# A normalized adjacency product with layer norm: row sums out of the product, far tiles summed on ScalarE, split products from row block 9 on

## The chip, the cores and the metric

One core of a Trainium2 chip. The metric is the device time of one execution in microseconds (us): the median of several runs on the same chip.

## What is computed

x is 8192 × 128, adj 8192 × 8192 (256 MB in f32, most entries zero, but treated as dense), the weight 128 × 128.

```
deg = jnp.sum(adj, axis=1)
d = deg ** (-0.5)
d = jnp.where(jnp.isinf(d), 0.0, d)
adj_norm = d[:, None] * adj * d[None, :]
out = adj_norm @ (x @ weight) + bias
x = _layernorm(x + out, axis=-1)      # eps 1e-5
```

The scale of a column j is known only when the whole row j has been summed, so a product with column block j has to wait until row block j has been read.

## The kernel before

The matrix is cut into 16 × 16 tiles of 512 × 512, 1 MB each, transposed by the host so that the contracted index lies on the 128 partitions (four blocks of 512 columns, 2048 numbers a partition). Row block i is "turn" i.

**First pass.** SP loads the 16 tiles of each row block in turn (line 321), each into a slot of SBUF that is free again when its last reader is done. VectorE adds all 16 into `sums` (line 365, 15 adds a row block), folds the 2048 columns to 512 (lines 370 and 375), and TensorE turns the fold into the row sums by a product with ones (line 574). Then the row chain: ScalarE copies the degree out of PSUM (482), POOL raises it to −0.5 (443), VectorE replaces infinities (332, 335), ScalarE scales the four blocks of x·W (486). Tiles left of the diagonal (j < i) are multiplied at once, since their columns' scales are known. Tiles on the diagonal and up to three or four columns right of it wait in SBUF for their column's scale; they are the "released" products of later row blocks. All tiles further right are only summed, and loaded again in the second pass. A plain product is four f32 matmuls of 128 × 512, issued as 8 instructions (line 593).

**Second pass and ending.** 67 tiles are loaded again. These, and the last column's products of rows 11 to 15, are split: ScalarE rounds half a tile to fp32r (`tile_hi`, line 471), VectorE subtracts it from the tile (`tile_lo`, line 353), and TensorE makes three fp32r products for each block of columns (lines 608, 609, 612), hi·lo, hi·hi and lo·hi, six instructions a half tile, with three halves in flight. The factors are split in the same way (461, 341). Partial results of rows 0 to 10 are parked in DRAM between the passes. Each finished row block goes through its last steps, at least four products apart: `whole_t` (386, 390), four transposes (627), the residual with x + bias (401; x + bias is formed by POOL in 448), squares (516), variance (412), power (452), shift (419), scaling (528) and store (532), each in a fixed round behind the last product.

**What sets the order.** Each engine runs its list in program order; a wait holds up all that is behind it on that engine. The ending's order comes from rounds:

```
WHOLE, TURN_BACK, RESIDUAL, SQUARES, VARIANCE, SHIFT, STORE = 1, 2, 3, 4, 5, 6, 7
APART = 4
last_steps_from.append(max(done, last_steps_from[-1] + APART) if e else done)
```

Of the kernel before, what the change touches and what calls it, by code (L numbers as in the profile page):

```python
# [5 lines left out]
def normalized_adjacency_layernorm(nc, adj_t, x, x_t, weight, bias, parked, out):  # L6

# [18 lines left out]
    ACT = mybir.ActivationFunctionType  # L26

# [9 lines left out]
    BAND = 3  # L37
    RING = 6
    LEAD = 6
    PIECES = 2  # L40
    PK = KB // PIECES
    IN_FLIGHT = 3
    BANKS = 6

    SCALED_IN_SLOT = CELLS // (KB * C)
    PIECE_SLOTS = 2 * IN_FLIGHT // PIECES  # L50
    OWN, LENT_BY_SCALED = "own", "scaled"
    PLACES = [(0, NT - 1), (OWN, NT), (1, NT - 1), (2, NT - 1), (LENT_BY_SCALED, NT - SCALED_IN_SLOT)]
    assert len(PLACES) == BAND + 2 and PIECE_SLOTS == 3

    def finds_a_place(row, col):
        return col - row == BAND + 1 and col < PLACES[row % (BAND + 2)][1]

    def waiting_columns(row):
        return [j for j in range(NT - 1, row - 1, -1) if j - row <= BAND or finds_a_place(row, j)]

    def load_order(row):


        lead = min(LEAD, row)
        only_summed = [j for j in range(NT - 1, row, -1) if j not in waiting_columns(row)]
        waiting = waiting_columns(row)
        at_once = list(range(row - 1, -1, -1))
        return only_summed + at_once[:lead] + waiting + at_once[lead:]

    def at_once(row):  # L70
        return list(range(row - 1, -1, -1))

    def waited_for(col):
        return [i for i in range(col + 1) if col in waiting_columns(i)]

    def held_back(row):

        return 0 if row < 6 else 1 if row < 12 else 2

    FIRST_DONE = min(i for i in range(NT) if len(waiting_columns(i)) == NT - i)  # L80
    PARKED = FIRST_DONE
    TURNS = NT + PARKED

    def row_of(turn):


        return turn if turn < NT else NT + PARKED - 1 - turn

    def second_columns(turn):
        row = row_of(turn)  # L90
        return [j for j in range(row, NT) if j not in waiting_columns(row)]

    def is_split(turn, col):
        return turn >= NT or (col == NT - 1 and turn >= FIRST_DONE)


    products = []
    for i in range(NT):
        products += [(i, j) for j in at_once(i)]
        products += [(k, i) for k in waited_for(i)]  # L100
    for t in range(NT, TURNS):
        products += [(t, j) for j in second_columns(t)]
    plain_no = {p: n for n, p in enumerate([p for p in products if not is_split(*p)])}
    split_products = [p for p in products if is_split(*p)]
    split_no = {p: n for n, p in enumerate(split_products)}
# [6 lines left out]
    band_slot = [RING + d * (d + 1) // 2 for d in range(BAND + 1)]  # L112
    FIRST_PLACE = RING + (BAND + 1) * (BAND + 2) // 2
    SLOTS = FIRST_PLACE + len(PLACES)

    factor_no = {j: n for n, j in enumerate(dict.fromkeys(j for _, j in split_products))}
    takes_first = {j: [p for p in split_products if p[1] == j][0] for j in factor_no}
    FACTORS = len(factor_no)
    FACTORS_IN_SLOT = CELLS // (2 * KB * C)

    ADDS = NT - 1 + 2

    def adds_through(row, position):


        return row * ADDS + max(position, 1)

    loads, slot_of, load_count = [], {}, {}  # L130
    uses, free_after, last_in_slot = [0] * SLOTS, [(0, 0, 0)] * SLOTS, [None] * SLOTS

    def load(turn, col, slot, adds):
        uses[slot] += 1
        loads.append((turn, col, slot, free_after[slot]))
        slot_of[turn, col], load_count[turn, col] = slot, uses[slot]
        free_after[slot] = (adds, plain_no.get((turn, col), -1) + 1, PIECES * (split_no.get((turn, col), -1) + 1))
        if turn < NT:
            last_in_slot[slot] = (turn, col)

    second_pass = [(t, j) for t in range(NT, TURNS) for j in second_columns(t)]
    second_slots = []
    passing = 0
    for t in range(NT):
        for pos, j in enumerate(load_order(t)):
            if finds_a_place(t, j):
                load(t, j, FIRST_PLACE + t % (BAND + 2), adds_through(t, pos))
            elif 0 <= j - t <= BAND:
                load(t, j, band_slot[j - t] + t % (j - t + 1), adds_through(t, pos))
            else:  # L150
                load(t, j, passing % RING, adds_through(t, pos))
                passing += 1
            if j == t:

                for dist in range(NT - t, BAND + 1):
                    second_slots.append(band_slot[dist] + (t - 1 - dist) % (dist + 1))
                    load(*second_pass[len(second_slots) - 1], second_slots[-1], 0)
    second_slots += [slot_of[k, NT - 1] for k in waited_for(NT - 1)]
    for n in range(BAND * (BAND + 1) // 2, len(second_pass)):
        load(*second_pass[n], second_slots[n % len(second_slots)], 0)  # L160

    WHOLE, TURN_BACK, RESIDUAL, SQUARES, VARIANCE, SHIFT, STORE = 1, 2, 3, 4, 5, 6, 7
    APART = 4
    last_steps_from = []
    for e in range(NT):
        done = split_no[last_of[FIRST_DONE + e]]
        last_steps_from.append(max(done, last_steps_from[-1] + APART) if e else done)  # L170

    def now(step, n):

        return [e for e in range(NT) if last_steps_from[e] + step == n]

    ROUNDS = last_steps_from[-1] + STORE + 1

    with ExitStack() as ctx:
# [8 lines left out]

        with nc.sbuf_tensor("scaled_as_tiles", [P, NT // SCALED_IN_SLOT, CELLS], f32) as scaled_as_tiles:
            pass
        scaled = sb("scaled", [P, NT * KB, C])  # L190
        sums = sb("sums", [P, CELLS])
        folded = sb("folded", [P, TILE])
        tiles_waiting = sb("tiles_waiting", [P, FIRST_PLACE - RING + 1, CELLS])
        with nc.sbuf_tensor("pieces_as_tiles", [P, PIECE_SLOTS, CELLS], f32) as pieces_as_tiles:
            pass
        tile_hi = sb("tile_hi", [P, IN_FLIGHT, PK * TILE], f32r)
        tile_lo = sb("tile_lo", [P, IN_FLIGHT, PK * TILE], f32r)
        park_out = sb("park_out", [P, TILE])
        xt_in = sb("xt_in", [P, TILE])
# [26 lines left out]
        def in_slot(slot):  # L226
            if slot < RING:
                return tiles_passing[:, slot, :]
# [446 lines left out]
```

## Time and profile before

| | |
|---|---|
| time, median of 3 runs | 1058.92 us (1057.84 to 1058.98) |
| the profiled execution: span, first to last instruction | 1056.0 us |
| TensorE busy | 910.1 us (86%), 2656 instructions |
| VectorE busy | 806.8 us (76%) |
| ScalarE busy | 242.8 us (23%) |
| POOL busy | 76.7 us (7%) |
| moved by DMA | 357.70 MB, mean 339 GB/s |
| plain products, split products | 184, 72 |
| tile loads of 1 MB | 323 |

The page gives no time of the profiled execution other than its span; the three runs' times take in what lies around it. A busy TensorE is not TensorE at its peak, as the ends of matmuls are modelled; its pace is best read from starts in order of time or from the chain of waits.

### The profile page before, as it was taken

The page shows a single profiled execution, that of the slowest core. Times are in us where ns is not written, and L with a number is a line of the kernel's source. Part 1 is how long each engine was busy: PE and PEld are TensorE (multiplying, and loading weights), DVE is VectorE, ACT ScalarE, POOL GpSimd, SP SyncE. Part 2 cuts the span into 40 slices and gives each one's busy share as a digit, 9 for nine tenths or more (in the row PEclk, how much of TensorE's full clock was granted, in tenths as well). Part 3 has the DMA queues.
Part 4 walks back from the last instruction along what each step waited for, and adds up shares of the span by engine and source line. Part 5 has one row for each costly group of instructions (what it writes and reads, how often), then busy time and mean ns, then how long its engine had stood idle before and what let it go on. Part 6 is the DMA issues. An engine that isn't in the chain of part 4 may idle for free.

```text
span 1056.0 us, 8016 instructions
## 1 busy us (share of the span) xinstructions
PE 910.1 (86%) x2656; PEld 481.3 (46%) x2656; DVE 806.8 (76%) x654; ACT 242.8 (23%) x455; POOL 76.7 (7%) x54
## 2 busy tenths in 40 slices
PE   0044484878999999999999999999999999999996
PEld 0022232334444444444444444444445766666674
DVE  6898998988988877776665646556275999999995
ACT  0000000000000000000000000000003888888885
POOL 0000000010000000000000000001000222222220
PEclk9986786989999999999999999999999999999998
DMA  9999999999999999888887869698493999999950
GB/s 380 421 422 421 421 421 421 421 421 421 420 385 418 393 339 378 323 325 304 305 312 257 321 249 333 209 369 312 196 369 107 346 346 349 380 363 365 385 201 20
DMA packets 69208, 357.70 MB, mean 339 GB/s; under 512 B 6320, under 2 KB 22960, under 8 KB 27824
## 3 DMA queue, kind: packets, MB, share of 16 engines
q1 hardware_dynamic: 48960, 342.97, 83.3%
q10 hardware_dynamic: 20208, 14.22, 4.1%
q8 instruction: 21, 0.34, 0.1%
q14 instruction: 19, 0.16, 0.1%
HBM read 350.09 MB, written 7.08 MB: 338 GB/s over the span
## 4 chain that ended last, share of the span: by engine, by line
PE 66%; DMA 12%; DVE 9%; ACT 6%; issue 5%; POOL 2%; SPq 0%; ACTq 0%; POOLq 0%; DVEq 0%
PE acc L593 57%; DMA tiles_waiting<-adj_t 9%; DVE tile_lo L353 4%; PE acc L612 2%; DVE sums L365 2%; ACT tile_hi L471 2%; PE acc L608 2%; PE acc L609 2%; PE turned L574 2%; ACT sums L528 2%; DMA out<-sums 1%; ACT folded L516 1%; POOL d L443 1%; DMA tiles_passing<-adj_t 1%; PE turned L562 1%
## 5 line engine op out<-in xcount | busy, mean ns | idle before, releaser
L593 PE MATMUL acc<-tiles_passing,scaled 128*128 128x512 f32 x960 | 421.8, 598 | 15.9 <-DMA tiles_passing<-adj_t 15.9
L365 DVE TENSOR_TENSOR sums<-sums,tiles_passing 128x2048 f32<-128x2048 f32 x155 | 355.3, 2292 | 79.0 <-DMA tiles_passing<-adj_t 72.1
L593 PEld LDWEIGHTS acc<-tiles_passing,scaled 128*128 128x128 f32 x960 | 182.2, 192 | 236.8 <-issue 220.6
L593 PE MATMUL acc<-tiles_waiting,scaled 128*128 128x512 f32 x448 | 204.6, 616 | 21.2 <-ACT scaled L486 21.2
L365 DVE TENSOR_TENSOR sums<-sums,tiles_waiting 128x2048 f32<-128x2048 f32 x61 | 139.8, 2292 | 59.3 <-DMA tiles_waiting<-adj_t 58.1
L353 DVE TENSOR_TENSOR tile_lo<-tiles_waiting,tile_hi 128x1024 fp32r<-128x1024 f32 x144 | 172.8, 1242 | 13.9 <-ACT tile_hi L471 13.9
L471 ACT ACTIVATE tile_hi<-tiles_waiting 128x1024 fp32r<-128x1024 f32 x144 | 146.9, 1053 | 27.7 <-PE acc L612 25.0
L593 PEld LDWEIGHTS acc<-tiles_waiting,scaled 128*128 128x128 f32 x448 | 88.3, 198 | 132.0 <-issue 132.0
L608 PE MATMUL acc<-tile_hi,factors 128*128 128x512 f32 x288 | 116.7, 405 | 7.1 <-ACT tile_hi L471 2.7
L609 PE MATMUL acc<-tile_hi,factors 128*128 128x512 f32 x288 | 114.0, 396 | 0.0
L482 ACT ACTIVATE degree<-turned 128x4 f32<-128x4 f32 x16 | 2.8, 174 | 470.3 <-PE turned L574 470.3
L612 PE MATMUL acc<-tile_lo,factors 128*128 128x512 f32 x288 | 96.3, 415 | 4.7 <-DVE tile_lo L353 4.0
L574 PE MATMUL turned<-ones,folded 128*128 128x1 f32 x128 | 19.1, 271 | 77.5 <-DVE folded L375 77.5
L443 POOL TENSOR_TENSOR d<-degree,minus_half 128x4 f32<-128x4 f32 x16 | 25.3, 1580 | 775.7 <-ACT degree L482 775.7
L608 PEld LDWEIGHTS acc<-tile_hi,factors 128*128 128x128 f32 x288 | 54.1, 188 | 28.3 <-issue 13.0
L365 DVE TENSOR_TENSOR sums<-tiles_passing 128x2048 f32<-128x2048 f32 x16 | 36.7, 2292 | 37.9 <-DMA tiles_passing<-adj_t 37.9
L612 PEld LDWEIGHTS acc<-tile_lo,factors 128*128 128x128 f32 x288 | 49.5, 188 | 33.9 <-DVE tile_lo L353 25.9
L609 PEld LDWEIGHTS acc<-tile_hi,factors 128*128 128x128 f32 x288 | 54.2, 188 | 11.4
L574 PEld LDWEIGHTS turned<-ones,folded 128*128 128x128 f32 x128 | 19.8, 227 | 86.4 <-DVE folded L375 81.1
L479 ACT ACTIVATE scaled<-turned 128x512 f32<-128x512 f32 x16 | 9.6, 598 | 207.2 <-PE turned L562 207.2
L452 POOL TENSOR_TENSOR rstd<-variance,minus_half 128x4 f32<-128x4 f32 x16 | 28.3, 1767 | 193.1 <-DVE variance L412 193.1
L593 PE MATMUL acc<-pieces_as_tiles,scaled 128*128 128x512 f32 x56 | 27.6, 639 | 5.2 <-ACT scaled L486 5.2
(38 smaller groups left out, 309.1 us busy)
## 6 DMA issues: line engine op xcount, KB each, us to landing
tiles_passing<-adj_t SPq DMA_DIRECT2D x187, 1024.0 KB, 7.9
tiles_waiting<-adj_t SPq DMA_DIRECT2D x128, 1024.0 KB, 7.5
pieces_as_tiles<-adj_t SPq DMA_DIRECT2D x7, 1024.0 KB, 14.4
xt_in<-x_t SPq DMA_DIRECT2D x16, 256.0 KB, 9.2
sums<-x ACTq DMA_DIRECT2D x16, 256.0 KB, 6.8
out<-sums ACTq DMA_DIRECT2D x16, 256.0 KB, 6.9
parked<-park_out ACTq DMA_DIRECT2D x11, 256.0 KB, 7.1
xt_in<-parked ACTq DMA_DIRECT2D x11, 256.0 KB, 7.5
```

Source lines behind the costliest of these rows:

```text
L353: nc.vector.tensor_tensor(tile_lo[:, m % IN_FLIGHT, :], tile(t, j)[:, span], tile_hi[:, m % IN_FLIGHT, :].bitcast(f32), ALU.subtract).then ...
L365: nc.vector.tensor_tensor(sums[:, :], before, tile(i, order[pos]), ALU.add).then_inc(added, 1)
L443: nc.gpsimd.tensor_tensor(d[:, i, :], degree[:, i, :], minus_half[:, :], ALU.pow).then_inc(powered, 1)
L452: nc.gpsimd.tensor_tensor(rstd[:, e % 2, :], variance[:, e % 2, :], minus_half[:, :], ALU.pow).then_inc(rstd_ready, 1)
L471: nc.scalar.activation(tile_hi[:, m % IN_FLIGHT, :], tile(t, j)[:, span], ACT.Copy).then_inc(hi_ready, 1)
L516: nc.scalar.activation(squares[:, k, :], z[:, b, k, :], ACT.Square, bias=minus_mean[:, b, k:k + 1], accum_out=square_sum[:, b, k:k + 1]).t ...
L528: nc.scalar.activation(z[:, b, k, :], z[:, b, k, :], ACT.Identity, bias=shift[:, b, k:k + 1], scale=rstd[:, b, k:k + 1]).then_inc(y_ready, 1)
L574: last = nc.tensor.matmul(degree_ps[:, i % 2, m:m + 1], folded[:, m * P:(m + 1) * P], ones[:, :], start=True, stop=True)
L593: mm = nc.tensor.matmul(acc[t % BANKS][:, :], scaled[:, j * KB + k, :], tile(t, j)[:, k * TILE:(k + 1) * TILE], start=(first and k == 0), ...
L608: nc.tensor.matmul(bank, lo, moving, start=(first and q == 0 and k == 0), stop=False)
L609: nc.tensor.matmul(bank, hi, moving, start=False, stop=False)
L612: mm = nc.tensor.matmul(bank, factors[:, factor_no[j], 0, q * PK + k, :], tile_lo[:, m % IN_FLIGHT, k * TILE:(k + 1) * TILE], start=False, ...
```

## The change

- The weight is centred (each row less its mean) and its first column set to one, so that x·W gives the row sum of x in column 0; column 0 of the factor is then set to 1 (`save_xw`). So row 0 of each accumulator gets the plain row sums of every tile multiplied. The means of the layer norm come from `total`, and the 127 other columns are centred already.
- VectorE adds only the waiting tiles, and one tile that fits no pair. After the fold, row 0 of the accumulator is added to row 0 of `folded`, once product (i, i−1) is done.
- Far tiles come from a second copy of the matrix in natural order (`adj_n`), four or two tiles' columns for 128 or 256 rows a load, and ScalarE sums them by an ACTIVATE with an accumulator. VectorE adds the parts to the degree (`add_parts`).
- Every product with column block 2 or later from step 9 on is split, in whole tiles: three buffers `tile_hi` of 2048 columns, `tile_lo` in the place of the tile itself.
- One list, `step(i)`, orders the work of all engines. Step i begins with x·W of block i, one product (HEAD), then the row chain of block i−1 with six products in between (MID), then the products it released and the rest, with the sums of row i spread among them. Loads are issued in the order of use, each into the slot that came free first.
- 7 accumulators, one bank for x·W, degree and transposes; x + bias moves from POOL to VectorE; `store` comes in round 9, not 7; rows and outputs lie as (t p k), four consecutive rows a partition.

```
-    BAND = 3
-    RING = 6
...
-    IN_FLIGHT = 3
-    BANKS = 6
...
+    BANKS = 7
+    OWN = 13
+    HI = 3
+    HEAD, MID = 1, 6
+    SPLIT_FROM = 9
+    PLAIN = 2
+    AHEAD = 1
+    REACH = [4, 4, 4, 4, 4, 3, 3, 3, 3, 3, 3, 3, 3, 2, 1, 0]
...
+    def step(i):
+
+        lower = [("product", i, j) for j in range(i)] if i < NT else [("product", t, j) for t, j in second]
+        ready = [item for item in lower if item[2] != i - 1]
+        head, mid = ready[:HEAD], ready[HEAD:HEAD + MID]
+        rest = [item for item in lower if item not in head + mid]
+        upper = []
+        if i < NT:
+            upper = [("far", i, n) for n in range(len(far_by_rows(i)[0]))] + [("sum", i, j) for j in summed(i)]
+        items = [("xw", i, 0)] if i < NT else []
+        items += head + ([("save", i, 0)] if i < NT else [])
+        if i == 0:
+            return items + upper
+        chain = [("fold", i - 1, 0), ("parts", i - 1, 0), ("guard", i - 1, 0), ("scale", i - 1, 0)]
+        chain += [("factor", i - 1, 0)] if i >= SPLIT_FROM and i > PLAIN else []
+        between = spread(chain, mid) if mid else chain
+        released = [("product", k, i - 1) for k in waited_for(i - 1)]
...
-    WHOLE, TURN_BACK, RESIDUAL, SQUARES, VARIANCE, SHIFT, STORE = 1, 2, 3, 4, 5, 6, 7
+    WHOLE, TURN_BACK, RESIDUAL, SQUARES, VARIANCE, SHIFT, STORE = 1, 2, 3, 5, 7, 8, 9
...
+                if what == "product":
+                    n = product_no[t, j]
...
+                    got += [("fetch", *p) for p in products[n + AHEAD:n + AHEAD + 1]]
...
+                    sp.dma_start(tiles[slot][:, :].rearrange("p (k c) -> p k c", k=blocks),
+                                 adj_n[t, j0 // 4, :, k0:k0 + blocks, at]).then_inc(tile_loaded[slot], 16)
+                else:
+                    sp.dma_start(tiles[slot][:, :].rearrange("p (k r) -> p k r", k=KB),
+                                 adj_t[row_of(t), j]).then_inc(tile_loaded[slot], 16)
...
+                if i >= 1:
+                    dve.wait_ge(added, base + 2)
+                    wait_product(dve, i, i - 1)
+                    nc.vector.tensor_tensor(folded[0:1, :], folded[0:1, :], acc[i % BANKS][0:1, :], ALU.add
+                                            ).then_inc(added, 1)
+
+            def add_parts(i):
+
+                dve.wait_ge(degree_product, i + 1)
...
+            def rest_of_tile(t, j):
+
+                n = split_no[t, j]
+                dve.wait_ge(hi_ready, n + 1)
+                wait_loaded(dve, (t, j))
+                nc.vector.tensor_tensor(tile_lo[slot_of[t, j]][:, :], tile(t, j), tile_hi[n % HI][:, :].bitcast(f32),
+                                        ALU.subtract).then_inc(lo_ready, 1)
...
+                nc.vector.tensor_tensor(x_in[:, b], x_in[:, b], bias_in[:, None, :].to_broadcast([P, KB, C]),
+                                        ALU.add).then_inc(xb_ready, 1)
+                dve.wait_ge(turned_back, e + 1)
                 dve.wait_ge(xb_ready, e + 1)
...
                 if e >= 2:
                     dve.wait_ge(y_stored[b], 16 * (e // 2))
+                    dve.wait_ge(variance_ready, e - 1)
...
+            def round_tile(t, j):
+
+                n = split_no[t, j]
+                wait_loaded(act, (t, j))
+                if n >= HI:
+                    wait_product(act, *split[n - HI])
+                elif n in lent_to:
+                    act.wait_ge(multiplied, lent_to[n])
+                nc.scalar.activation(tile_hi[n % HI][:, :], tile(t, j), ACT.Copy).then_inc(hi_ready, 1)
...
+                for k in range(blocks):
+                    last = nc.scalar.activation(rows[:, k, :], rows[:, k, :], ACT.Copy,
+                                                accum_out=parts[:, i % 2, parts_of(i).index(j0), k0 + k:k0 + k + 1])
...
+                for k in range(KB):
+                    lo, hi = (factors[:, j, part, k, :] for part in (0, 1))
+                    columns = slice(k * TILE, (k + 1) * TILE)
+                    nc.tensor.matmul(bank, lo, tile_hi[n % HI][:, columns], start=(first and k == 0), stop=False,
+                                     skip_group_check=again)
+                    nc.tensor.matmul(bank, hi, tile_hi[n % HI][:, columns], start=False, stop=False,
+                                     skip_group_check=again)
+                    if k == 0:
+                        pe.wait_ge(lo_ready, n + 1)
+                    mm = nc.tensor.matmul(bank, hi, tile_lo[slot][:, columns], start=False,
+                                          stop=(last and k == KB - 1), skip_group_check=again)
```

## Rows read from the trace of the kernel before

**Rows 1.** The page, part 1: engine, busy us (share of the span) and instructions.

```profile
PE 910.1 (86%) x2656; PEld 481.3 (46%) x2656; DVE 806.8 (76%) x654; ACT 242.8 (23%) x455; POOL 76.7 (7%) x54
```

**Rows 2.** Stretches: from:to, length, busy us of PE, PEld, DVE, ACT, POOL, clock, DMA share, GB/s.

```profile
125.00:166.00 41.00, 25.66 (x64) 12.50 (x64) 36.50 (x20) 2.05 (x6) 2.36 (x1) 0.79 1.01 420
...
238.00:279.00 41.00, 37.85 (x97) 17.55 (x97) 36.43 (x20) 2.65 (x7) 1.01 (x1) 0.96 1.02 421
...
689.00:756.00 67.00, 67.00 (x170) 30.65 (x169) 36.56 (x19) 2.63 (x8) 2.69 (x1) 1.00 0.74 274
...
860.00:920.00 60.00, 56.74 (x230) 39.69 (x229) 55.93 (x96) 51.84 (x96) 13.34 (x8) 1.00 1.00 361
```

**Rows 3.** Chain of waits in order of time: start us, us, what.

```profile
255.60 0.80 PE turned L574 x8
...
259.54 19.10 PE acc L593 x40
278.64 0.89 PE turned L562 x8
279.53 17.17 PE acc L593 x40
...
386.13 0.79 PE turned L574 x8
...
800.34 0.79 PE turned L574 x8
```

**Rows 4.** POOL in order of time: start us, us, operation.

```profile
827.39 1.39 POOL L452 TENSOR_TENSOR rstd<-variance,minus_half 128x4 f32<-128x4 f32 x1 [18.68 <-DVE variance L412]
...
1002.80 1.93 POOL L452 TENSOR_TENSOR rstd<-variance,minus_half 128x4 f32<-128x4 f32 x1 [9.33 <-DVE variance L412]
```

**Rows 5.** TensorE in order of time, the last products and transposes.

```profile
1041.80 0.63 PE L612 MATMUL acc<-tile_lo,factors 128*128 128x512 f32 x2
...
1043.20 0.63 PE L612 MATMUL acc<-tile_lo,factors 128*128 128x512 f32 x2
...
1046.02 0.66 PE L627 MATMUL turned<-ident,whole_t 128*128 128x128 f32 x4 [0.79 <-DVE whole_t L390]
```

**Rows 6.** Groups by line and shape: count | busy us, mean ns | idle before.

```profile
L365 DVE TENSOR_TENSOR sums<-sums,tiles_passing 128x2048 f32<-128x2048 f32 x155 | 355.3, 2292 | 79.0 <-DMA tiles_passing<-adj_t 72.1
...
L353 DVE TENSOR_TENSOR tile_lo<-tiles_waiting,tile_hi 128x1024 fp32r<-128x1024 f32 x144 | 172.8, 1242 | 13.9 <-ACT tile_hi L471 13.9
L471 ACT ACTIVATE tile_hi<-tiles_waiting 128x1024 fp32r<-128x1024 f32 x144 | 146.9, 1053 | 27.7 <-PE acc L612 25.0 <-ACT sums L528 2.6
...
L370 DVE TENSOR_TENSOR sums<-sums 128x1024 f32<-128x1024 f32 x16 | 19.6, 1225 | 0.5
...
L401 DVE SCALAR_TENSOR_TENSOR sums<-turned,d,sums 128x128 f32<-128x128 f32 x64 | 18.6, 342 | 1.4 <-PE turned L627 0.8 <-DMA out<-sums 0.5
...
L419 DVE TENSOR_TENSOR shift<-minus_mean,rstd 128x4 f32<-128x4 f32 x16 | 15.7, 979 | 1.1 <-POOL rstd L452 1.1
L516 ACT ACTIVATION_READ_ACCUMULATOR folded<-sums,minus_mean 128x1 f32 x64 | 12.0, 187 | 0.0
...
L390 DVE TENSOR_TENSOR whole_t<-acc,xt_in 128x512 f32<-128x512 f32 x11 | 7.5, 686 | 1.8 <-PE acc L612 1.8
L461 ACT ACTIVATE factors<-scaled 128x512 fp32r<-128x512 f32 x11 | 6.8, 622 | 5.6 <-PE acc L593 4.0 <-ACT sums L528 1.0 <-issue 0.5
```

**Rows 7.** VectorE in order of time, the last row block.

```profile
1045.27 0.69 DVE L390 TENSOR_TENSOR whole_t<-acc,xt_in 128x512 f32<-128x512 f32 x1 [1.82 <-PE acc L612]
...
1051.32 0.16 DVE L419 TENSOR_TENSOR shift<-minus_mean,rstd 128x4 f32<-128x4 f32 x1 [1.13 <-POOL rstd L452]
```

**Rows 8.** The stores of out, from issue to landing.

```profile
DMA to landing us min/median/max: 2.3/6.9/14.1
```

More of the change, by code:

```diff
@@ L58, in waiting_columns @@
[L58 to L71, printed above, removed]
@@ L93, in is_split @@
[L93 to L105, printed above, removed]
+    BANKS = 7
@@ new lines, in parts_of, with waited_for, spread @@
+    def parts_of(i):
+        return sorted({j0 for j0, _, _, _ in far_by_rows(i)[0]})
+    FIRST_DONE = min(i for i in range(NT) if not far(i))
+    TURNS = NT + FIRST_DONE
+    def row_of(turn):
+        return turn if turn < NT else 0 if turn == NT else TURNS - turn
+    def waited_for(j):
+        return [i for i in range(j + 1) if j in waiting(i)]
+    second = [(t, j) for t in range(NT, TURNS) for j in far(row_of(t))]
+    def spread(body, extra):
+        out, put = [], 0
+        for n, item in enumerate(body):
+            want = len(extra) * (n + 1) // len(body)
+            out += extra[put:want] + [item]
+            put = max(put, want)
+        return out + extra[put:]
@@ new lines, in lent_until @@
+    def lent_until(slot):
+        if slot < HI:
+            return place["fetch", split[slot][0], split[slot][1]]
+        if slot >= HI + OWN:
+            return place["xw", 2 * (slot - HI - OWN), 0]
+        return len(order)
+    loads, slot_of, load_count = [], {}, {}
+    uses, free_at, free_after, lent_to = [0] * SLOTS, [-1] * SLOTS, [None] * SLOTS, {}
+    for n, (what, t, j) in enumerate(order):
+        if what == "far":
+            key, until, after = ("far", t, j), n, ("far", far_no[t, j] + 1)
+        elif what == "sum" and j in far(t):
+            key, until, after = (t, j), n + 1, ("sum", added_by(t, j))
+        elif what == "sum" or (what == "fetch" and (t >= NT or j < t)):
+            key, until, after = (t, j), place["product", t, j], ("product", product_no[t, j] + 1)
+        elif what == "xw":
+            loads.append(("x", t, 0, None))
+            continue
+        else:
+            continue
+        fits = [s for s in range(SLOTS) if lent_until(s) > until
+                and (after[0] == "product" or HI <= s < HI + OWN)]
+        slot = min(fits, key=lambda s: (free_at[s], lent_until(s)))
+        loads.append((key, t, j, free_after[slot]))
+        uses[slot] += 1
+        slot_of[key], load_count[key] = slot, uses[slot]
+        free_at[slot], free_after[slot] = until, after
+        if after[0] == "product":
+            lent_to[slot] = after[1]
@@ L166, in normalized_adjacency_layernorm @@
+    ending = [(t, j) for what, t, j in steps[NT] if what == "product"]
+    ending_no = {p: n for n, p in enumerate(ending)}
+    WHOLE, TURN_BACK, RESIDUAL, SQUARES, VARIANCE, SHIFT, STORE = 1, 2, 3, 5, 7, 8, 9
     APART = 4
@@ L464, in round_piece @@
[L464 to L472 removed]
+                nc.scalar.activation(factors[:, j, 1], scaled[:, j, 0], ACT.Copy).then_inc(factor_hi_ready, 1)
@@ L645, in _ @@
+            for n, items in enumerate(rounds()):
+                for what, t, j in items:
+                    if what == "parts":
+                        degrees(t)
+                    elif what == "product":
+                        multiply(t, j)
                 for e in now(TURN_BACK, n):
```

670 lines of the change are left out of this document (373 added, 297 removed).

## The prediction

> **What bounds the kernel now.** I read the busy shares first, then the stretches, then the chain of waits, then single rows. TensorE is busy 910 us of a span of 1056.0, VectorE 807 [rows 1]. The stretches show three regimes [rows 2]. Up to about 240 us the DMA engines are full at 420 GB/s and TensorE works 25.7 us of 41, at a mean granted clock of 0.79 (a mixture of the levels 1.2 and 2.4 GHz): a row block of 16 tiles costs 41 us, whatever the engines do. From 259.5 to 808 us the chain of waits is TensorE alone [rows 3]: 5 products (40 instructions) in 17.17 us, so 3.43 us a plain product, and 0.89 + 0.80 us a row block for x·W and the degree. The last 250 us are the split products; there VectorE is busy 93% and the pace of one finished row block (four products) is 13.5 us: 13 periods between two POOL rows at 827.39 and 1002.80 [rows 4], 3.37 us a product, though TensorE alone could do a half product every 1.40 us (1041.80 to 1043.20), 2.80 a product [rows 5].
>
> A difference of 0.2% (2.1 us) is about what a measurement of this kernel can tell from none. The profiled execution's span is 1056.0 us; the median of the runs is 1058.92, so 2.9 us lie around the span, and I add them at the end.
>
> **The change, part by part.** I counted instructions by following the planner's loops of the diff.
>
> *Loads.* 329 tile loads take the place of 323 (73 instead of 67 in the second pass). Six more at 41/16 = 2.5 us make 15 us of DMA, all in the second pass, where TensorE needs 2.80 us a tile against 2.5: cost 0; without that cover 15 us. The first stage keeps 16 loads a row block, so 41 us.
>
> *VectorE in the first pass.* Lower tiles are no longer added: their row sums come out of the product's row 0, through the ones column. Adds of 2.29 us fall from 240 to 54 (5, 4, 5, 4, ... 1, 0 a row block) [rows 6]. Where DMA or TensorE is the bound this alone gives nothing; it makes room for the splitting. 66 far loads (80 ACTIVATE instructions, as a load of two columns takes two) go to ScalarE. None is in the trace at 2048 columns: 512 columns take 622 ns and 1024 take 1053, so 0.84 ns a column and 1.92 us for 2048, plus 0.19 for the accumulator read: 2.1 us. At most ten of them a row block is 21 of 41 us, beside the DMA: 0. Bounds: 1.7 us by the columns alone, 2.3 as two halves with one read; neither changes anything, as ten times 2.3 is still under 41.
>
> *Plain into split products.* Before: 1472 instructions of line 593 / 8 = 184 plain, 72 split. After: 80 plain, 176 split (12, 12, 13, 14, 15, 16, 17 in steps 9 to 15, 77 in the end). 104 × (3.43 − 2.80) = −65.5 us on TensorE, all behind row block 9, where it is the bound. The price is on the others: one ScalarE rounding of 1.92 us and one VectorE subtraction of 2.29 us (a tensor_tensor of the same width as the add; two halves took 1.24 each) for each split product.
>
> *Up to the degree of row block 8.* Before it stands at 386.1 us. Now 69 products lie ahead of it instead of 65 (all of steps 0 to 8, and three of step 9), but x columns and DMA keep their pace. The degree of block 5 comes three products later, at about 261 instead of 255.6; then 35 plain and one split product with three x·W and degrees: 120 + 2.8 + 5 = 128 us, where DMA alone wants 123. So 261 + 128 + 3 (the wait of block 5 for its factors, 3.2 us in the trace) = 392 us.
>
> *Steps 9 to 15.* TensorE needs, with 1.7 us for x·W and degree: 42.2, 42.2, 45.0, 47.8, 50.6, 53.4, 56.2, together 337. VectorE: split products and adds together 16, 15, 17, 17, 17, 17, 17 times 2.29, plus 3.8 for the row chain (1.23 for the fold of 1024 columns, 0.69 for each of three operations of 512 columns, by the row of whole_t, and 0.17 for each of three small ones): 40.4, 38.2, then 42.7. But its order is fixed, and "parts" waits for the degree product, which stands behind x·W and three products on TensorE: 0.89 + 3.43 + 3.43 + 2.80 + 0.80 = 11.3 us after the last product of the block. Ahead of it VectorE has 0.69 (third fold) + 2.29 (one tile) and, being behind when it is the bound, about 1.3 more: it stands still for 7 us. Everything queued behind (the tiles of the next products, then the adds) is late by that. So a step costs max(TensorE, VectorE + 7): 47.4, 45.2, 49.7, 49.7, 50.6, 53.4, 56.2 = 352. The row chain itself, 4.0 us from degree to scaled factors [rows 3] and some 4 us of other queued work, stands beside four products of 2.80: hidden, and 3 to 5 us a step if not. From step 12 on 14 tile slots hold 10 waiting tiles; a slot is freed only three products (8.4 us) ahead of its next use against about 5 us of landing and queueing: I take 1.3 us for each of three steps, 4 together; bounds 0 and 15. Degree of block 15: 392 + 352 + 4 = 748 us, before 800.3.
>
> *The ending.* 74 of 77 products stand behind that degree. VectorE's work a finished row block: 4 × 2.29, whole_t 0.69, the addition of bias and x 0.69 (moved here from POOL), four residuals 1.2 to 1.7 (L401 and its accumulator read), 0.17 for the first column, 0.16 variance, 0.16 shift: 12.3 to 12.8. The shift takes 0.16 us at the end of the trace, where POOL stands still, but 0.98 in the mean [rows 6, 7], as POOL's addition ran beside it; that addition is gone. TensorE: 4 × 2.80 + 0.6 for the transposes = 11.8. Of today's 13.5 VectorE is busy 93%, 12.6, and loses 0.9 in waits; I keep that loss: 12.3 + 0.9 = 13.2. Fourteen such periods, 185 us, and 18 products without one at 2.9, 52 us. Then the last block's chain, 10.8 us from the last product (about 1045.2) to the end, unchanged. 748 + 185 + 52 + 11 = 996 us of span.
>
> The sum: 996 + 3 = 999, rounded to **998 us**, 5.8% below the median.
>
> One rule speaks against this. In the trace a wait of 3.2 us of TensorE at 256.4 is followed by 19.10 us for five products instead of 17.17 [rows 3]: 1.9 us lost after the wait has ended; the ending's small waits (under 1 us) leave the granted clock at 1.00 [rows 2]. The Trainium skill, page "TensorE: Matmul & The Clock Gate", section "HAM oscillation — how this bites in real kernels", says that a matmul kernel that waits between bursts falls back to the slow clock, and pays for it again at each burst. By that rule the steps 9 to 15 would be dearer than my sum; the second rival prices it from the rows.
>
> **The rivals.**
> 1. *TensorE stays the bound throughout.* VectorE's standstill is made up by running three tiles ahead. For it: in the ending buffers of three halves sufficed for 3.37 us a product. Against: VectorE has 41 us of work for 42 of TensorE, nothing to make it up with. 392 + 336 + 74 × 2.80 + 10 + 11 + 3 = 959 us.
> 2. *A wait in the place of the one removed.* If ScalarE's fixed order (scale, then two roundings, then the factor) leaves TensorE without work for 3 us in each step, a step loses 3 + 1.9 by the row above, 7 × 4.9 = 34 us: 1033 us. The same size comes from the ending: the store is issued in round 9 and the residual two row blocks on wants its buffer in round 11, some 6.8 us later, while a store of out lands in 6.9 us in the median and 14.1 at worst [rows 8]; 2.5 us × 14 = 35. For it: this is two rounds, before it was four. Against: x and out now move in pieces of 2 KB instead of 512 B.
> 3. *The loads don't keep their form.* Tiles now name four runs of 512 numbers. Were they moved in smaller packets at the 361 GB/s of the stretch with many small packets [rows 2], the first 246 us would take 421/361 as long, 41 more: 1040 us.
> 4. *Slower than before: the rounding chain sets the pace.* Whole tiles instead of halves, one fetch ahead, and two engines in fixed order: if rounding and subtraction stand one behind the other (1.92 + 2.29 = 4.2 us a product), 99 × 1.4 + 74 × 1.0 = 213 us more: about 1210. It decides from 0.35 us a split product above my mean of 3.2. For it: already today VectorE waits for tile_hi and TensorE for tile_lo in the ending. Against: three buffers of whole tiles let them overlap, and today's three halves give 3.37.
>
> **How the numbers follow.** Forecast (970 to 1025) 0.65; rival 1 0.12; rival 2 0.12; rival 3 0.02; rival 4 0.09, of which a little ends near 1056. Faster 0.88, same 0.03, slower 0.09. For 8 in 10 the range reaches over most of rivals 1 and 2: 962 to 1044.
>
> **What would show it.** In the changed profile: degrees near 392 us (block 8) and 748 (block 15); the first six row blocks at 41 us each with DMA at 420 GB/s; split products at 1.4 us for six instructions where nothing is waited for; VectorE idle about 7 us before "parts" in steps 9 to 15; a period of about 13.2 us in the ending with a shift of 0.16 us; the granted clock 1.00 from 280 us on. It is wrong if TensorE waits for tile_hi or tile_lo by more than 0.4 us a product, if a load waits for a slot for long from step 9 on, or if the degree of block 8 is late already.

## The result, and the profile after

The changed kernel takes 1027.86 us in the median (1024.51 to 1028.58), the kernel before on the same chip 1058.38: a ratio of 0.9707, 95% interval 0.9691 to 0.9723. It is 2.9% faster; 5.8% was forecast, 998 us in a range of 962 to 1044. The time lies in the range, but half of the gain is missing, and the parts below show where.

The page of the changed kernel, its span and busy times:

```profile
span 1026.7 us, 8717 instructions
...
PE 838.7 (82%) x3072; PEld 556.1 (54%) x3072; DVE 617.3 (60%) x561; ACT 562.4 (55%) x671; POOL 74.8 (7%) x38
```

TensorE has 71 us less to do than in [rows 1], VectorE 189 less, and ScalarE more than twice as much. Yet the span falls by 29 us only: no engine is at its limit throughout. The stretches (columns as in [rows 2]):

```profile
134.00:175.00 41.00, 25.20 (x67) 11.74 (x66) 12.42 (x12) 17.37 (x23) 1.01 (x1) 0.79 1.01 421
216.00:260.00 44.00, 36.10 (x90) 16.45 (x89) 12.13 (x11) 14.45 (x23) 1.01 (x1) 0.90 0.96 374
260.00:300.00 40.00, 38.75 (x100) 17.74 (x99) 7.42 (x8) 14.76 (x25) 1.01 (x1) 0.98 0.97 379
392.00:490.00 98.00, 88.11 (x349) 61.45 (x348) 75.12 (x46) 59.80 (x59) 5.99 (x2) 1.00 0.95 359
490.00:592.00 102.00, 96.69 (x398) 70.80 (x397) 84.30 (x49) 57.33 (x45) 5.99 (x2) 1.00 0.89 344
592.00:762.00 170.00, 168.26 (x713) 128.82 (x711) 136.26 (x80) 109.55 (x79) 7.00 (x3) 1.00 0.92 352
820.00:880.00 60.00, 51.85 (x223) 38.72 (x221) 48.90 (x69) 46.05 (x67) 11.91 (x4) 1.00 0.94 343
```

Three things are to be seen. From 134 to 175 us the DMA is full at 421 GB/s, as in [rows 2]; from 216 to 300 it is not, 374 and 379, where the kernel before had 421 from 238 to 279. In the first pass from 392 us TensorE is busy 88.1 of 98 us, then 96.7 of 102, then 168.3 of 170: it stands 17 us in all. In the ending it is busy 51.9 of 60 us, VectorE 48.9: both stand, at a granted clock of 1.00. Between 300 and 1000 us the clock fell once, at 904 us; what went before it is shown with rival 2 below.

POOL's powers date the row chain (the degree product of block 8 ends at 406.2 us, that of block 15 at 762.9) and the ending's periods:

```profile
406.38 3.00 POOL L552 TENSOR_TENSOR d<-degree,minus_half 128x4 f32<-128x4 f32 x1 [41.65 <-DVE degree L439]
...
763.09 2.99 POOL L552 TENSOR_TENSOR d<-degree,minus_half 128x4 f32<-128x4 f32 x1 [50.92 <-DVE degree L439]
...
799.63 2.98 POOL L560 TENSOR_TENSOR rstd<-variance,minus_half 128x4 f32<-128x4 f32 x1 [32.96 <-DVE variance L507]
...
842.09 2.98 POOL L560 TENSOR_TENSOR rstd<-variance,minus_half 128x4 f32<-128x4 f32 x1 [11.09 <-DVE variance L507]
...
985.68 2.98 POOL L560 TENSOR_TENSOR rstd<-variance,minus_half 128x4 f32<-128x4 f32 x1 [9.02 <-DVE variance L507]
```

| stretch | forecast | measured |
|---|---|---|
| to the degree of block 8 | 392 | 406 |
| from there to the degree of block 15 | 356 | 357 |
| ending, with the last chain | 248 | 264 |
| span | 996 | 1026.7 |

("Degree" is the end of the degree product; the power starts 0.2 us later.) The period of the ending is (985.68 − 799.63) / 13 = 14.3 us in the mean, mostly 14.1, against 13.5 before [rows 4] and 13.2 in the forecast. Groups of the changed kernel, with the new forms:

```profile
L469 DVE TENSOR_TENSOR tile_lo<-tile,tile_hi 128x2048 fp32r<-128x2048 f32 x169 | 383.9, 2289 | 88.9 <-ACT tile_hi L603 88.5 <-DVE total L536 0.4
L603 ACT ACTIVATE tile_hi<-tile 128x2048 fp32r<-128x2048 f32 x169 | 319.0, 1911 | 114.1 <-PE acc L778 71.6 <-DMA tile<-adj_t 33.0 <-ACT sums L682 6.2
...
L611 ACT ACTIVATE tile<-tile 128x2048 f32<-128x2048 f32 x52 | 98.6, 1897 | 7.1 <-DMA tile<-adj_n 7.1
...
L560 POOL TENSOR_TENSOR rstd<-variance,minus_half 128x4 f32<-128x4 f32 x16 | 43.7, 2732 | 211.7 <-DVE variance L507 211.7
...
L514 DVE TENSOR_TENSOR shift<-total,rstd 128x4 f32<-128x4 f32 x16 | 2.6, 162 | 13.1 <-POOL rstd L560 13.1
```

The rounding of a whole tile takes 1.91 us (1.92 from the slope of two rows), the subtraction 2.29, the shift 0.16: all as forecast. The power of rstd takes 2.7 us in the mean and 2.98 in most periods. It took 1.39 to 1.93 before [rows 4], where the shift took 0.98 [rows 6]: what the shift gained the power lost, and in a worse place. Two instructions of TensorE three apart in the list, in a stretch without waits:

```profile
506.55 0.39 PE L778 MATMUL acc<-tile_lo,factors 128*128 128x512 f32 x1
...
507.23 0.39 PE L778 MATMUL acc<-tile_lo,factors 128*128 128x512 f32 x1
```

0.68 us for three, so 2.72 us for the twelve of a split product, a little under the 2.80 of [rows 5].

### The profile page after: what moved, and what is told of

Same layout as the page of the kernel before. It is cut to its first block and busy times, and to the rows that moved or that the text cites. A ratio compares the mean times of both kernels' runs of the same rounds, so it can differ in the third digit from the quotient of the medians.

```text
span 1026.7 us, 8717 instructions
## 1 busy us (share of the span) xinstructions
PE 838.7 (82%) x3072; PEld 556.1 (54%) x3072; DVE 617.3 (60%) x561; ACT 562.4 (55%) x671; POOL 74.8 (7%) x38
## 5 line engine op out<-in xcount | busy, mean ns | idle before, releaser
L469 DVE TENSOR_TENSOR tile_lo<-tile,tile_hi 128x2048 fp32r<-128x2048 f32 x169 | 383.9, 2289 | 88.9 <-ACT tile_hi L603 88.5
L603 ACT ACTIVATE tile_hi<-tile 128x2048 fp32r<-128x2048 f32 x169 | 319.0, 1911 | 114.1 <-PE acc L778 71.6
L778 PE MATMUL acc<-tile_lo,factors 128*128 128x512 f32 x676 | 273.2, 404 | 44.9 <-DVE tile_lo L469 44.8
L772 PE MATMUL acc<-tile_hi,factors 128*128 128x512 f32 x704 | 281.8, 400 | 1.8 <-DVE factors L461 1.8
L774 PE MATMUL acc<-tile_hi,factors 128*128 128x512 f32 x704 | 275.6, 392 | 0.0
L760 PE MATMUL acc<-tile,scaled 128*128 128x512 f32 x456 | 206.1, 605 | 44.2 <-DMA tile<-adj_t 44.2
L778 PEld LDWEIGHTS acc<-tile_lo,factors 128*128 128x128 f32 x676 | 127.4, 189 | 100.5 <-DVE tile_lo L469 75.5
L760 PEld LDWEIGHTS acc<-tile,scaled 128*128 128x128 f32 x456 | 86.7, 194 | 148.6 <-issue 101.9
L772 PEld LDWEIGHTS acc<-tile_hi,factors 128*128 128x128 f32 x704 | 133.0, 189 | 30.9 <-DVE factors L461 5.2
L774 PEld LDWEIGHTS acc<-tile_hi,factors 128*128 128x128 f32 x704 | 132.9, 189 | 29.2 <-issue 1.7
L611 ACT ACTIVATE tile<-tile 128x2048 f32<-128x2048 f32 (+1 forms) x80 | 127.8, 1599 | 12.0 <-DMA tile<-adj_n 12.0
L408 DVE TENSOR_TENSOR sums<-sums,tile 128x2048 f32<-128x2048 f32 x28 | 64.1, 2289 | 5.4 <-DMA tile<-adj_t 5.3
## 6 DMA issues: line engine op xcount, KB each, us to landing
xt_in<-x_t SPq DMA_DIRECT2D x16, 256.0 KB, 12.8
```

The source lines that it names most:

```text
L408: nc.vector.tensor_tensor(sums[:, :], before, tile(i, j), ALU.add).then_inc(added, 1)
L469: nc.vector.tensor_tensor(tile_lo[slot_of[t, j]][:, :], tile(t, j), tile_hi[n % HI][:, :].bitcast(f32), ALU.subtract).then_inc(lo_ready, 1)
L603: nc.scalar.activation(tile_hi[n % HI][:, :], tile(t, j), ACT.Copy).then_inc(hi_ready, 1)
L611: last = nc.scalar.activation(rows[:, k, :], rows[:, k, :], ACT.Copy, accum_out=parts[:, i % 2, parts_of(i).index(j0), k0 + k:k0 + k + 1])
L760: mm = nc.tensor.matmul(bank, scaled[:, j, 0, k, :], tile(t, j)[:, k * TILE:(k + 1) * TILE], start=(first and k == 0), stop=(last and k == ...
L772: nc.tensor.matmul(bank, lo, tile_hi[n % HI][:, columns], start=(first and k == 0), stop=False, skip_group_check=again)
```

## The experiments

Theory A said: TensorE is the bound from row block 9 on, so the splitting is the gain. The gain lost up to 406 us goes to slots that run out while the row chain stands behind three products; steps 9 to 12 wait for VectorE, which stands before the degree; and in the ending ScalarE is kept from rounding for 5.3 us a period by squares, the wait for the shift, and the store. The rivals said: slots are short whatever the order, buffers of tile_hi set the pace, or VectorE's own order sets the ending. All twelve runs are told here; ratios are to the kernel before.

**One part alone: the splitting of the first pass.**

```
-    SPLIT_FROM = 9
+    SPLIT_FROM = 16
```

> Products of steps 9 to 15 stay plain, only the ending is split. Theory A (the splitting is what gained, since TensorE is the bound of steps 9 to 15): 99 products x 0.63 = 62 us more on TensorE in these steps, 337 + 62 = 399 us against the 357 measured in the changed kernel, so about 1068 us, and VectorE's wait before the parts costs nothing. Rival B (VectorE and the slots already set the pace of these steps, and the splitting brings little): 1027 to 1040 us.

1073.77 us, ratio 1.0152 (1.0125 to 1.0179). The powers of blocks 8 and 15 in its trace:

```profile
414.51 1.01 POOL L552 TENSOR_TENSOR d<-degree,minus_half 128x4 f32<-128x4 f32 x1 [45.41 <-DVE degree L439]
...
813.26 3.00 POOL L552 TENSOR_TENSOR d<-degree,minus_half 128x4 f32<-128x4 f32 x1 [63.90 <-DVE degree L439]
```

398.8 us between them, where 399 had been worked out for TensorE alone, and 356.7 in the changed kernel. The stretch from the degree of block 8 to that of block 15, in this run and in the changed kernel (columns as above):

```profile
414.30:813.10 398.80, 395.98 (x1013) 185.26 (x1013) 78.30 (x79) 44.87 (x89) 7.44 (x7) 1.00 0.83 310
```

```profile
406.20:762.90 356.70, 340.25 (x1413) 254.06 (x1413) 288.83 (x169) 220.45 (x179) 18.97 (x7) 1.00 0.92 350
```

The splitting of the first pass is worth 46 us; without it the rest of the change is 1.5% slower than the kernel before. TensorE's busy time in the stretch falls by 55.7 us, near the 99 × 0.63 = 62 us worked out, but its standing grows from 2.8 to 16.5 us, so that 42 us arrive.

**The order of the row chain.** Fold and degree product ahead of the six middle products, in steps up to 8 (e2) and in all (e3):

```
         between = spread(chain, mid) if mid else chain
+        if mid and i < 9:
+            between = chain[:2] + spread(chain[2:], mid)
```

> In steps up to 8 the fold and the degree product come ahead of the six middle products. Theory A (three products ahead of the degree hold up the row chain while ScalarE stands before its far tiles, so the slots run out and the DMA loses 11 us between 175 and 300 us): DMA back at 420 GB/s, degree of block 8 some 10 us earlier or more, 1015 to 1019 us. Rival B (the slots are short because of the tiles that wait, whatever the order): 1025 to 1029 us.

> As the run before it, in all steps. Theory A (VectorE stands 7 us a step before the parts, and this sets steps 9 to 12): another 10 to 15 us less, 1002 to 1008 us. Rival B (the chain needs the products that were ahead of it as cover, or TensorE's wait for tile_hi is set by the three buffers): no better than the run before it, or 5 us worse.

e2: 1024.57 us, ratio 0.9690 (0.9671 to 0.9709). e3, with `if mid and True`: 1021.18 us, ratio 0.9660 (0.9635 to 0.9685). Theory A fell on e2: the DMA's rate stayed at 373 and 378 GB/s in the stretches from 216 to 300 us, and the difference of 3 us is within the intervals. Block 7's degree came 9 us earlier, but that is only the place of the degree in the list; by 392 us TensorE had been busy only 1.8 us longer. e3 gains 7 us against the changed kernel, of which 3 in steps 9 to 15 (353.4 instead of 356.7). If VectorE's wait for the degree had cost 12 us or more there, they would have come back. It did not exist: in the changed kernel VectorE waited 1.2 us before the parts of block 8, 0.7 at block 14 and not at all at the other six. (In e3, where the degree comes early, such a wait appears: 23.0 us in the eight blocks.) What VectorE does wait for is ScalarE. The waits from 392 to 490 us (us in total, times, longest):

```profile
DVE tile_lo L469 <- ACT tile_hi L603: 16.4, 7, 7.6
...
ACT tile_hi L603 <- DMA tile<-adj_t: 11.3, 7, 3.1
PE acc L778 <- DVE tile_lo L469: 9.2, 12, 1.4
```

TensorE waits for tile_lo, VectorE for tile_hi, and ScalarE for a tile from DRAM: 11.3 us in seven times. The load is one first link. There is a second: at the start of each of the steps 10 to 15 ScalarE stands 6.9 to 8.2 us until TensorE has made x·W, which it is to copy out of PSUM, with the next roundings queued behind that copy; VectorE's longest wait, 7.6 us, lies behind one of these. Which of the two costs TensorE how much, these runs don't say; those on slots take out the first, and none takes out the second.

**Slots.** One more buffer tile_hi for one slot less (e6), and fewer waiting tiles (e8):

```
-    OWN = 13
-    HI = 3
+    OWN = 12
+    HI = 4
```

> Four buffers tile_hi, and 12 tile slots instead of 13. Theory A (steps 4 to 12 lose time because slots are short; the ending's period is set by VectorE and what it waits for): degree of block 8 later by 3 us or more, waits of ScalarE for tiles up, ending unchanged, 1030 to 1045 us. Rival B (TensorE and ScalarE wait for each other through three buffers): the ending's period falls by 1 us, 1012 to 1022 us.

1050.06 us, ratio 0.9919 (0.9904 to 0.9933). The degree of block 8 came 7.7 us later, the steps 9 to 15 took 376.2 us, 19.5 more, and the ending's period stayed at 14.1. ScalarE's wait for tiles from 490 to 592 us, in the changed kernel and in this one:

```profile
ACT tile_hi L603 <- DMA tile<-adj_t: 11.2, 8, 3.5
```

```profile
ACT tile_hi L603 <- DMA tile<-adj_t: 30.2, 13, 4.0
```

The run changes two things at once: with one slot less and one buffer of roundings more it is 22 us slower, and the fourth buffer does not shorten the ending's period. (Up to step 8 the buffers of roundings serve as slots too, though not for far tiles, so there one slot that a far tile can use is gone.) Not all of the 19.5 us is waiting: the granted clock fell to 0.95 between 490 and 592 us, and TensorE was busy 348.2 us instead of 340.3 with the same 1413 instructions.

```
-    REACH = [4, 4, 4, 4, 4, 3, 3, 3, 3, 3, 3, 3, 3, 2, 1, 0]
+    REACH = [4, 4, 3, 3, 3, 3, 3, 2, 2, 2, 2, 3, 3, 2, 1, 0]
```

> Rows 2, 3, 4 keep one waiting tile less, rows 7 to 10 also; seven more tiles are loaded again in the second pass and multiplied there as split products. Theory A (slots are short from step 4 to 12, so the DMA loses 11 us up to 300 us and ScalarE waits 22 us for tiles between 392 and 592 us): DMA at 420 GB/s up to 300 us, degree of block 8 10 us earlier, and fewer waits for tiles; the ending gets seven products more, 7 x 3.2 = 22 us, for 3 plain (10 us) and 4 split (11 us) taken away: 1012 to 1022 us. Rival B (the DMA is slower there for another reason than slots): 1027 to 1035 us.

1005.81 us, ratio 0.9503 (0.9489 to 0.9517): 22 us faster than the changed kernel, with seven more megabytes to load. SP's waits in the changed kernel from 216 to 300 us, and below them three stretches of this run:

```profile
SPq L368 <- PE acc L760: 59.8, 9, 18.8
SPq L371 <- PE acc L760: 16.6, 7, 3.9
```

```profile
216.00:260.00 44.00, 41.70 (x111) 19.35 (x111) 12.64 (x12) 15.19 (x26) 1.01 (x1) 1.00 1.02 419
260.00:300.00 40.00, 38.10 (x98) 17.50 (x97) 10.13 (x10) 15.04 (x25) 1.01 (x1) 0.96 1.02 420
392.00:490.00 98.00, 92.40 (x379) 67.30 (x379) 77.21 (x48) 67.56 (x67) 8.66 (x3) 1.00 1.01 419
```

The DMA is at 419 to 420 GB/s in all three, where it had 374, 379 and 359. The degree of block 8 comes at 391.5 us, 14.7 earlier, but this run has also moved products out of the way, so not all of that is slots. Block 5's degree has the same 33 products ahead of it in both; its power in the changed kernel and in this run:

```profile
275.08 1.01 POOL L552 TENSOR_TENSOR d<-degree,minus_half 128x4 f32<-128x4 f32 x1 [49.45 <-DVE degree L444]
```

```profile
266.58 1.01 POOL L552 TENSOR_TENSOR d<-degree,minus_half 128x4 f32<-128x4 f32 x1 [41.12 <-DVE degree L444]
```

So slots are worth 8.5 us there. Between blocks 5 and 8 the products (2, 6) and (3, 7) are gone, 2 × 3.43 = 6.9 us of TensorE's time, against 6.2 gained. The steps 9 to 15:

```profile
391.50:726.20 334.70, 323.62 (x1353) 243.47 (x1353) 273.67 (x162) 212.21 (x173) 20.97 (x7) 1.00 0.95 371
```

They take 22.0 us less, of which five split products that have left are 5 × 2.72 = 13.6. (The planner takes away two plain and five split products, not three and four.) TensorE's standing falls from 16.5 to 11.1 us. ScalarE's waits for tiles between 392 and 750 us fall from 33.0 to 0.9 us, so late tiles were about 5 us of the 16.5. The other 11 TensorE stands with the tiles in time, and what causes them stays open: ScalarE's wait for x·W is still there (45.8 us in six times), and no run was made without it. The ending, with seven products more, is 14.7 us longer.

A waiting tile holds its slot for three or four row blocks. While it does, SP stands before a slot that a product has yet to free: 60 of 84 us before far loads alone, with the matrix's next tiles queued behind in SP's order.

**The ending.** First a run that leaves out work: POOL writes ones into rstd, so the outputs are not scaled by the deviation.

```
-                nc.gpsimd.tensor_tensor(rstd[:, e % 2, :], variance[:, e % 2, :], minus_half[:, :], ALU.pow
-                                        ).then_inc(rstd_ready, 1)
+                nc.gpsimd.memset(rstd[:, e % 2, :], 1.0).then_inc(rstd_ready, 1)
```

> POOL writes ones into rstd instead of computing the power -0.5 of the variance (the outputs are not scaled by the deviation). Theory A (the power takes 2.7 us beside VectorE's subtraction instead of 1.0, and variance, power, shift and store stand one behind the other in the fixed orders of VectorE and ScalarE): the period of the ending falls from 14.1 to 12.2 to 12.8 us, 18 to 25 us less, 1003 to 1010 us. Rival B (the ending is set by the three buffers of tile_hi, or by TensorE, and the power is beside it): 1022 to 1028 us.

1015.58 us, ratio 0.9592 (0.9577 to 0.9607). 12 us less, where theory A wanted 18 to 25, and a period of mostly 13.1 to 13.5 us, 13.6 in the mean. Its rows of shift and rstd:

```profile
L514 DVE TENSOR_TENSOR shift<-total,rstd 128x4 f32<-128x4 f32 x16 | 2.5, 156 | 0.2 <-POOL rstd L560 0.2
...
L560 POOL MEMSET rstd<- 128x4 f32 x16 | 1.6, 101 | 244.0 <-DVE variance L507 244.0
```

VectorE's wait for rstd fell from 13.1 to 0.2 us. So the power is on the loop, with about 1 us in most periods, but it is not the whole excess over TensorE's 11.8. The loop in the changed kernel, VectorE first, then ScalarE (start us, us):

```profile
841.85 0.16 DVE L507 TENSOR_SCALAR variance<-square_sum 128x4 f32<-128x4 f32 x1
841.92 2.28 DVE L469 TENSOR_TENSOR tile_lo<-tile,tile_hi 128x2048 fp32r<-128x2048 f32 x1
845.10 0.16 DVE L514 TENSOR_TENSOR shift<-total,rstd 128x4 f32<-128x4 f32 x1 [0.90 <-POOL rstd L560]
845.18 2.29 DVE L469 TENSOR_TENSOR tile_lo<-tile,tile_hi 128x2048 fp32r<-128x2048 f32 x1
847.39 0.68 DVE L480 TENSOR_TENSOR whole_t<-acc,xt_in 128x512 f32<-128x512 f32 x1
849.44 4.49 DVE L469 TENSOR_TENSOR tile_lo<-tile,tile_hi 128x2048 fp32r<-128x2048 f32 x2 [1.36 <-ACT tile_hi L603]
```

```profile
840.39 1.92 ACT L603 ACTIVATE tile_hi<-tile 128x2048 fp32r<-128x2048 f32 x1 [1.45 <-PE acc L778]
842.22 0.39 ACT L669 ACTIVATE sums<-sums,total 128x128 f32<-128x128 f32 x1
...
843.88 0.34 ACTq L641 DMA_DIRECT2D sums<-x  x1
845.36 1.65 ACT L682 ACTIVATE sums<-sums,shift,rstd 128x128 f32<-128x128 f32 x4 [1.51 <-DVE shift L514]
...
847.49 1.91 ACT L603 ACTIVATE tile_hi<-tile 128x2048 fp32r<-128x2048 f32 x1 [0.48 <-ACT sums L682]
```

The variance is ready at 842.0, POOL takes 2.98 us, and the shift starts at 845.10 after 0.90 us of waiting. ScalarE has done its squares and issued a load at 843.9, waits 1.51 us for the shift, scales until 847.0, and only then rounds the next tile (847.49). VectorE waits 1.36 us for that. So one late power stops two engines. The Trainium skill, page "SBUF — State Buffer", section "Who interferes with whom", says that a VectorE instruction with two SBUF inputs contends with a GpSimd instruction that reads SBUF, and that the order of issue decides which of the two waits. The trace agrees where VectorE is first: a power alone took 1.0 us, one issued 0.17 us behind the start of a subtraction of 2.28 us takes 2.98, and a memset in its place 0.10. It does not where POOL is first, near the end of the trace:

```profile
1007.46 2.29 DVE L469 TENSOR_TENSOR tile_lo<-tile,tile_hi 128x2048 fp32r<-128x2048 f32 x1 [0.35 <-ACT tile_hi L603]
...
1007.20 1.01 POOL L560 TENSOR_TENSOR rstd<-variance,minus_half 128x4 f32<-128x4 f32 x1 [18.53 <-DVE variance L507]
```

Both take their usual time, though the subtraction starts within the power.

Moving the rounds is the way to take the wait out without leaving anything out:

```
-    WHOLE, TURN_BACK, RESIDUAL, SQUARES, VARIANCE, SHIFT, STORE = 1, 2, 3, 5, 7, 8, 9
+    WHOLE, TURN_BACK, RESIDUAL, SQUARES, VARIANCE, SHIFT, STORE = 1, 2, 3, 4, 5, 6, 7
```

> Squares, variance, shift and store in rounds 4, 5, 6, 7 as before the change. Theory A (in the ending ScalarE does squares, waits for the shift and stores in one round, 5.3 us without a rounding, more than three buffers bridge): the period falls from 14.1 to about 13.4 us, 10 us less, 1016 to 1020 us. Rival B (VectorE's order, or the wait for the store of out, sets the period): 1025 to 1030 us.

1030.67 us, ratio 0.9743 (0.9728 to 0.9757), a period of 14.6: so taking squares and store apart in this way did not help, and theory A's account of the block was wrong or incomplete.

```
+    WHOLE, TURN_BACK, RESIDUAL, SQUARES, VARIANCE, SHIFT, STORE = 1, 2, 3, 4, 5, 7, 8
```

> Squares, variance, shift and store in rounds 4, 5, 7, 8: the shift comes two rounds after the variance, so that VectorE and ScalarE needn't wait for POOL's power. Theory A (the power is on the loop of the ending): period 12.8 to 13.4 us, 10 to 18 us less, 1009 to 1017 us. Rival B (VectorE's order and ScalarE's one-round block set it): 1025 to 1031 us, as with the rounds 4, 5, 6, 7.

1043.55 us, ratio 0.9857 (0.9841 to 0.9874), a period of 15.9. Two waits grew (820 to 880 us):

```profile
ACT sums L669 <- DVE sums L500: 7.2, 4, 2.6
...
ACT tile_hi L603 <- DVE whole_t L480: 4.8, 3, 1.6
```

With squares in round 4 ScalarE stands before a residual of round 3 that VectorE hasn't finished, and its roundings stand behind. The granted clock is 0.94 in this stretch, where it is 1.00 in e4, so part of the loss is the clock. How the 15.9 are made up was not taken apart further, and squares in round 4 were not tried by themselves. The two runs suggest leaving the squares two rounds behind the residual and moving only the variance:

```
+    WHOLE, TURN_BACK, RESIDUAL, SQUARES, VARIANCE, SHIFT, STORE = 1, 2, 3, 5, 6, 8, 9
```

> The changed kernel with the variance in round 6 instead of 7, and nothing else. Theory A (ScalarE's and VectorE's wait for POOL's power is about 1 us of the ending's period of 14.1, whatever came before): period 13.1 to 13.6 us, 1013 to 1019 us. Rival B (the 11 us of the combined run came from its other slots and order): 1024 to 1028 us.

1015.09 us, ratio 0.9594 (0.9576 to 0.9613), with most periods at 13.1:

```profile
849.96 2.98 POOL L560 TENSOR_TENSOR rstd<-variance,minus_half 128x4 f32<-128x4 f32 x1 [10.11 <-DVE variance L507]
863.05 2.98 POOL L560 TENSOR_TENSOR rstd<-variance,minus_half 128x4 f32<-128x4 f32 x1 [10.11 <-DVE variance L507]
```

12.8 us less than the changed kernel, for one number: as much as the run without the power. The power still takes 2.98 us, but nothing waits for it as long: from 820 to 880 us VectorE's wait for rstd is gone (3.6 us in the changed kernel) and ScalarE's for the shift falls from 6.3 to 2.3 us.

**The parts together.** Early chain and fewer waiting tiles (e10); four more loads on top (e11, `REACH = [4, 3, 3, 3, 3, 2, 2, 2, 2, 2, 2, 2, 3, 2, 1, 0]`); e10 with the variance in round 6 (e13).

> The fewer waiting tiles of e8_reach2 together with the early row chain of e3_chain_all. Theory A (the two waits are separate: slots, and the order of the row chain): the 6.7 us of the early chain come on top, 997 to 1002 us. Rival B (the early chain only helped because slots were short): 1004 to 1010 us.

> As e10, with rows 1, 5 and 6 and row 11 keeping one waiting tile less as well; four more loads, 340 in all, and 88 products in the ending. Theory A (slots still short): degree of block 8 earlier again, total 992 to 999 us. Rival B (with e8 the slots are enough, and each further product of the ending costs 14.1 / 4 = 3.5 us for the 2.8 to 3.4 us that it takes away): 1 to 6 us slower than e10.

> As e10, with the variance in round 6 and not 7: POOL's power has a round more before the shift of round 8. Theory A (of the ending's 14.1 us about 1 us is VectorE's and ScalarE's wait for the power, as the run with a set rstd showed): period 13.2 to 13.6 us, 6 to 12 us less than e10. Rival B (the wait only moves: the variance then waits for ScalarE's squares): no less than e10, or slower.

e10: 999.73 us, ratio 0.9460 (0.9440 to 0.9480); the early chain's 6 us come on top of the 22 of e8, so they are separate. e11: 1002.57 us, 0.9475 (0.9461 to 0.9489): no further gain from fewer waiting tiles, as its rival said. e13: 988.68 us, ratio 0.9343 (0.9330 to 0.9357), the fastest of all, 39 us under the changed kernel and 70 under the one before.

## Why the prediction was right and wrong

- *The sign and the cause of the gain*: right. The splitting in steps 9 to 15 is worth 46 us net (e1). That these steps took 398.8 us without it, where 399 had been worked out, is in part luck: TensorE was busy 396.0 and stood 2.8.
- *To the degree of block 8*: wrong by 14 us, all of it there at block 5 already (275 us, where 261 was forecast); from there to block 8 the forecast 131 us were 131. Two steps failed. The first is "x columns and DMA keep their pace", the 41 us a row block at 420 GB/s. I checked the slots only from step 12 on, and gave them 4 us. The DMA ran at 374 to 379 GB/s from 216 to 300 us, and e8, with slots freed, has it at 419 to 420 and block 5's degree 8.5 us earlier. e2 showed that the order of the chain was not the cause of the low rate. The second is the 5.4 us given to the three products that now lie ahead of block 5's degree: e10, which puts two of them behind it, has its power at 259.58, 7.0 us before e8's, and 2 × 3.43 is 6.9.
- *Steps 9 to 15*: the number was right (356 against 357), the reason wrong. The "standstill of 7 us" of VectorE before the parts was 1.2 us at block 8 and less or nothing at the others. TensorE needed 340 us, not 337, and stood 16.5. About 5 of these come from tiles that arrive late (e8); for the other 11 the traces show the wait, TensorE for tile_lo, and not its cause. In the sum I had 15 us for the standstill and 4 for the slots; that the total fits is luck.
- *The ending*: wrong by 16 us. The failed step is "I keep that loss", the 0.9 us of waits a period. "That addition is gone" held for the shift, 0.16 us as forecast, but the sum had no term for the power, which grew from 1.9 to 3.0 us beside a subtraction twice as long. The loss is 14.3 − 12.3 = 2.0 us a period, not 0.9: 14 × 1.1 = 15 us. e5 and e14 put 12 to 13 us of it on the variance, power and shift, with the wait that they cause on ScalarE; with the variance one round earlier (e14) the period is 13.3 us in the mean, near the forecast 13.2. Two long periods, told under rival 2, hold 3.6 us more than the others.
- *Prices of single operations*: right, all within 0.1 us, but for the power, which had none.
- *The rivals*: rival 1 (959 us) fell, as TensorE stood 16.5 us in steps 9 to 15 and 40 in the ending. Rival 3 fell: 421 GB/s with the new loads. Rival 4 fell: roundings and subtractions overlap. Rival 2 came true once. The store of out landed in 6.4 us in the median and VectorE waited for it 5.3 us in all, against 35 forecast; but behind the longest of these waits TensorE stood too, and its clock fell:

```profile
900.67 0.35 DVE L496 SCALAR_TENSOR_TENSOR sums<-turned,d,sums 128x127 f32<-128x127 f32 x1 [2.70 <-DMA out<-sums]
```

```profile
904.36 0.79 PE L778 MATMUL acc<-tile_lo,factors 128*128 128x512 f32 x1 [3.40 <-DVE tile_lo L469]
```

```profile
905.00:910.00 5.00, 5.00 (x13) 3.91 (x12) 3.44 (x4) 4.06 (x6) 0.17 (x1) 0.50 0.63 234
```

VectorE waits 2.70 us for the store, TensorE then stands 3.40 us for tile_lo, and from there to about 910 us the granted clock is 0.50, the level of 1.2 GHz. The period that ends with the 2.70 us took 16.7 us, and the one before it, with 1.1 us of waiting for the store, 15.1, where most took 14.1. The next one, with the slow clock in it, took 14.1: TensorE had time to spare there. The Trainium skill, page "TensorE: Matmul & The Clock Gate", section "HAM oscillation — how this bites in real kernels", says that TensorE falls back to the slow clock when it waits between bursts; the trace agrees in this one place, and from 300 to 880 us, where its longest wait was 2.2 us, the granted clock is 1.00.

## What to carry to other kernels

When work that frees SBUF late (tiles that wait for a later scale) shares slots with a stream of loads, count the free slots at every stage, not only at the end: one slot less, with a buffer more, cost 22 us here, and seven tiles loaded twice instead of kept waiting gained 22. A fixed order by rounds can be tuned by one number, but only against a trace: squares, variance, shift and store in earlier rounds cost 16 us (e9), the variance alone one round earlier gained 13. And a forecast that hits the time of a stage says nothing of its reason until the reason has been taken away in a run.

## What was not expected of the hardware

A GpSimd power of 128 × 4 numbers took 1.0 us when VectorE stood and 2.98 us when it was issued just behind the start of a subtraction of 128 × 2048, although it touches four columns: a short POOL step that comes second lasts nearly as long as its own time and the VectorE instruction's together. One power that came first, 0.26 us ahead of such a subtraction, took 1.01 us and cost the subtraction nothing. A split product of three fp32r passes ran at 2.72 us in the first pass, 0.227 us an instruction, against 0.233 in the ending of the kernel before. The DMA's busy share read 0.96 while its rate had fallen from 421 to 374 GB/s: it was the rate, not the share, that showed the missing slots.
